# Which operand stands and which moves in a graph convolution's edge sums

## The chip, the cores and the metric

The kernel runs on one core of a Trainium2 chip. A core has five engines, each with an instruction stream of its own: TensorE (matrix products; PE in the profile, and PEld for its loading of the operand that stands in the array), VectorE (DVE), ScalarE (ACT), GpSimd (POOL) and SyncE (SP, which here only issues DMAs). They wait for each other through semaphores. The metric is the time of one execution on the device, in microseconds (us).

## What is computed

The program is a graph network with 10000 nodes, 512 features and 5000 edges: a normalised graph convolution of three layers, a routed feed-forward part with 32 experts, an attention over the edges, and a second routed feed-forward part. Only the graph convolution is touched. For each of its three layers:

```python
mu = jnp.mean(x, axis=0)
var = jnp.var(x, axis=0)
x = (x - mu) * jax.lax.rsqrt(var + EPS) * gamma[i] + beta[i]
h = x * src_norm
agg = jax.ops.segment_sum(h[src], dst, num_segments=N) * dst_norm
x = jax.nn.relu(agg @ W[i] + b[i])
```

A row of `agg` is a weighted sum of gathered rows, one for each edge into a node. The edges are sorted by their destination, so 128 edges in a row make a tile, and the sum over a tile is a product with a 128x128 matrix that holds the weights of the edges (`adj`).

## The kernel before

The edges, padded to 5120, are 40 tiles of 128 rows (`ET` = 40). `gcn_layer` is called three times, once for each layer, and each call is a phase with a barrier at its end. All engines go through the same 40 tiles, each in its own stream of steps. A list of stages sets the order: an entry `(lag, f)` means that in step s the engine does the work `f` for tile s - lag, and the entries of the list are done from left to right. `tiles` makes this a hardware loop over groups of four steps (`R` = 4), with the first and last steps written out.

- **GpSimd** gathers the 512 features of the 128 source rows of a tile into `xt` by an indirect DMA (lines 714 and 717). In layer 0, where the rows have to be normalised first, `root` raises the variance to the power -1/2 and makes the shift (lines 723 and 726).
- **VectorE** in layer 0 takes the statistics of each gathered row (`stats`, lines 134 to 137). In all layers `lower` (line 881) takes the rest that the rounding of the sums leaves, `lower_carry` (line 890) the rest of a carried row, `differ` (line 900) the relu, and in layers 0 and 1 `add` (lines 906 and 907) sums for the next layer's moments.
- **ScalarE** in layer 0 normalises the rows (`norm`, line 797). `heighten` (line 803) copies the sums from PSUM, rounded, `stage_w` (line 809) copies a small matrix of weights, `carry` (line 813) a row, and `sq_diff` (lines 818 and 819) prepares the moments.
- **TensorE** has three stages in a step: `project` for tile s - lag, 12 products with 512 columns each (lines 772 to 774), which multiply the sums by the weights in a high and a low part; `aggregate` (line 760), the edge sums; and `close` (line 782), one product with 33 rows, which ends the accumulation that `project` began.

`aggregate` makes the sums turned, features by edges, since `project` needs them as the standing operand: for each block of 128 features the gathered rows stand in the array, and `adj` moves through it as 128 columns. Each of these fp32 products is two passes in the profile, so there are eight in a tile. Each output of 128x512 is a bank of PSUM, and `psA` has four banks.

`project_c` (line 750), called once in `aggregate` after the third tile, multiplies a vector by the layer's weights; from its result VectorE makes a row in `lower_row` (lines 865 to 867), a DMA spreads it (line 699), and the first `close` waits for that.

In the rows, `gcn_` names are tiles of the layer's phase (`gcn_psZ` is `psZ`), and `two_` those of the last phase.

Of the kernel before, what the change touches and what calls it, by code (L numbers as in the profile page):

```python
# [15 lines left out]
P = 128  # L16
# [64 lines left out]
def tiles(eng, n, stages, ring=2):  # L81
# [7 lines left out]
    def step(s, r):  # L89
        for lag, f in stages:  # L90
            if not isinstance(s, int) or 0 <= s - lag < n:
                f(s - lag, (r - lag) % ring)
# [7 lines left out]
    for s in range(max(start, stop), n + most):  # L100
        step(s, s)


# [535 lines left out]
def gcn_layer(nc, g, layer, source, place, first, total, square, last, rows):  # L639
# [10 lines left out]
    with Phase(nc, f"gcn{layer}") as ph:  # L650
# [18 lines left out]
        rstd = ph.sb("rstd", [P, R])  # L669
        shift = ph.sb("shift", [P, R])  # L670
        agg_hi = ph.sb("agg_hi", [P, R, C, P], F32R)
        agg_lo = ph.sb("agg_lo", [P, R, C, P], F32R)
# [5 lines left out]
        psV = ph.ps("psV", [P, 512])  # L678
        psA = ph.ps("psA", [P, R, 512])
        psZ = ph.ps("psZ", [P, 2, 512])  # L680
# [5 lines left out]
                                              "projected", "carry_high", "carried", "differed", "squared", "added"))  # L686
        high, low, vparts, w_high, w_low = (ph.sem(n) for n in ("high", "low", "vparts", "w_high", "w_low"))
        zeroed, zero_stored, waited = ph.sem("zeroed"), ph.sem("zero_stored"), ph.sem("waited")
        block = ph.block()
# [50 lines left out]
        def _(pe):  # L740
# [12 lines left out]
            def aggregate(s, j):  # L753
                if first:
                    at_least(pe, normed, s, 0)
                else:
                    landed(pe, landed_x, s, j, R)
                at_least(pe, low, s, R)
                for h in range(C):
                    mm = pe.matmul(psA[:, j, h * P:(h + 1) * P], xn[:, j, h * P:(h + 1) * P], g.adj[:, tile(s), :],  # L760
                                   start=True, stop=True)
                mm.then_inc(aggregated, 1)
                if isinstance(s, int) and s == R - 2:
                    project_c()

            def project(s, j):
# [9 lines left out]
            def close(s, j):  # L776
# [5 lines left out]
                pe.matmul(psZ[:, j % 2, :], ws[:, j, :], vb[:, :], start=False, stop=True).then_inc(projected, 1)  # L782
            tiles(pe, ET, [(L + 3, project), (L, aggregate), (L + 3, close)], R)

        @block.scalar
        def _(act):
# [7 lines left out]
            def norm(s, j):  # L794
# [3 lines left out]
                    .then_inc(normed, 1)  # L798

            def heighten(s, j):  # L800
                at_least(act, aggregated, s, 0)
                at_least(act, projected, s, R)
                act.copy(agg_hi[:, j, :, :].rearrange("p c l -> p (c l)"), psA[:, j, :]).then_inc(high, 1)
                if isinstance(s, int) and s == 0:
                    raise_weights()
# [9 lines left out]
            def sq_diff(s, j):  # L815
# [4 lines left out]
                    .then_inc(squared, 1)  # L820
            tiles(act, ET, [(L + 4, carry)] + ([(1, norm)] if first else []) + [(L + 1, heighten), (L + 1, stage_w)]
                  + ([] if last else [(L + 5, sq_diff)]), R)

        @block.vector
        def _(v):
# [52 lines left out]
            def lower(s, j):  # L878
                at_least(v, high, s, 0)
                at_least(v, projected, s, R)  # L880
                v.tensor_tensor(agg_lo[:, j, :, :].rearrange("p c l -> p (c l)"), psA[:, j, :],
                                agg_hi[:, j, :, :].rearrange("p c l -> p (c l)").bitcast(F32), ALU.subtract).then_inc(low, 1)
# [20 lines left out]
            def add(s, j):  # L903
# [3 lines left out]
                v.tensor_tensor(square[:, :], square[:, :], dsq[:, j, :], ALU.add).then_inc(added, 1)  # L907
            tiles(v, ET, ([] if last else [(L + 6, add)]) + [(L + 4, lower_carry), (L + 4, differ), (L + 1, lower)]
                  + ([(0, stats)] if first else []), R)
# [1435 lines left out]
```

## Time and profile before

| What | Time |
|---|---|
| median of 3 runs | 3929.25 us (3929.16 to 3936.58) |
| the profiled execution | 3931.07 us |
| its span | 3929.4 us |
| TensorE busy | 3238.0 us, 82% of the span |
| VectorE busy | 2492.0 us, 63% |
| ScalarE busy | 1346.3 us, 34% |
| GpSimd busy | 1235.9 us, 31% |
| line 760, all passes of layers 1 and 2 | 640 passes |
| line 760, all passes of layer 0 | 320 passes |

The shares are averages over very different phases; the three layers of the graph convolution lie between 348 and 932 us of the span. Spans of groups of instructions overlap, since a pass of TensorE is counted until its results are out, while the next one has begun. So the distance from one start to the next tells more of a stream than the mean duration of one. A timeline merges neighbouring instructions of a line: x8 means eight of them, with the time from the first start to the last end.

### The profile page before, as it was taken

The page shows a single profiled execution, that of the slowest core. Times are in us where ns is not written, and L with a number is a line of the kernel's source. Part 1 is how long each engine was busy: PE and PEld are TensorE (multiplying, and loading weights), DVE is VectorE, ACT ScalarE, POOL GpSimd, SP SyncE. Part 2 cuts the span into 40 slices and gives each one's busy share as a digit, 9 for nine tenths or more (in the row PEclk, how much of TensorE's full clock was granted, in tenths as well). Part 3 has the DMA queues.
Part 4 walks back from the last instruction along what each step waited for, and adds up shares of the span by engine and source line. Part 5 has one row for each costly group of instructions (what it writes and reads, how often), then busy time and mean ns, then how long its engine had stood idle before and what let it go on. Part 6 is the DMA issues. An engine that isn't in the chain of part 4 may idle for free. (4 is left out here: it accounts for less than half of the span.)

```text
span 3929.4 us, 61612 instructions
## 1 busy us (share of the span) xinstructions
PE 3238.0 (82%) x18274; PEld 2735.7 (70%) x18275; DVE 2492.0 (63%) x5781; ACT 1346.3 (34%) x2520; POOL 1235.9 (31%) x1606
## 2 busy tenths in 40 slices
PE   6845889997774117999999999999779992969999
PEld 1213667776773107999999999999658882857766
DVE  7855877645676874545445444544278886957776
ACT  4633655421111004444444444444211111114443
POOL 4752532223551002232332322322123320025552
PEclk9977999997555558999999999999889995989999
DMA  4313323335993015544444445444221211146663
GB/s 154 101 25 106 106 91 123 102 123 182 302 304 114 0 22 143 143 104 137 140 99 134 117 126 142 106 132 112 50 87 53 59 43 42 64 121 147 158 158 103
DMA packets 250358, 449.57 MB, mean 114 GB/s; under 512 B 65632, under 2 KB 71073, under 8 KB 249591
## 3 DMA queue, kind: packets, MB, share of 16 engines
q1 hardware_dynamic: 176425, 280.66, 21.8%
q0 software_dynamic: 62368, 145.38, 17.0%
q10 hardware_dynamic: 11318, 20.54, 1.4%
q8 instruction: 119, 1.95, 0.2%
q14 instruction: 128, 1.05, 0.1%
HBM read 319.38 MB, written 126.83 MB: 114 GB/s over the span
## 5 line engine op out<-in xcount | busy, mean ns | idle before, releaser
L1432 PE MATMUL experts_psU<-experts_x_hi,experts_up_hi 128*128 128x312 f32 (+1 forms) x1408 | 442.1, 314 | 21.7 <-issue 15.3
L1461 PE MATMUL experts_psY<-experts_hid_hi,experts_dn_hi 128*128 128x312 f32 (+1 forms) x1408 | 439.3, 312 | 0.0
L1433 PE MATMUL experts_psU<-experts_x_lo,experts_up_hi 128*128 128x312 f32 (+1 forms) x1408 | 435.9, 310 | 0.0
L1434 PE MATMUL experts_psU<-experts_x_hi,experts_up_lo 128*128 128x312 f32 (+1 forms) x1408 | 434.8, 309 | 0.0
L1462 PE MATMUL experts_psY<-experts_hid_lo,experts_dn_hi 128*128 128x312 f32 (+1 forms) x1408 | 431.6, 307 | 0.0
L1463 PE MATMUL experts_psY<-experts_hid_hi,experts_dn_lo 128*128 128x312 f32 (+1 forms) x1408 | 430.1, 305 | 0.0
L1391 POOL DMA_INDIRECT experts_xg<-xn,experts_token_i x96 | 123.2, 1283 | 664.3 <-DVE experts_token_i L1558 644.7
L1597 DVE TENSOR_TENSOR experts_hid_lo<-experts_hid,experts_hid_hi 128x312 fp32r<-128x312 f32 (+1 forms) x352 | 161.3, 480 | 250.7 <-ACT experts_hid L1524 250.7
L1522 ACT ACTIVATE experts_hid_hi<-experts_psU,experts_bup 128x312 fp32r<-128x312 f32 (+1 forms) x352 | 183.3, 521 | 319.2 <-PE experts_psU L1434 317.4
L1432 PEld LDWEIGHTS experts_psU<-experts_x_hi,experts_up_hi 128*128 128x128 f32 (+1 forms) x1408 | 264.4, 188 | 23.2 <-issue 20.5
L1589 DVE TENSOR_TENSOR experts_dn_lo<-experts_dn_raw,experts_dn_hi 128x1536 fp32r<-128x1536 f32 (+1 forms) x128 | 207.9, 1624 | 98.3 <-ACT experts_dn_hi L1500 98.2
L1462 PEld LDWEIGHTS experts_psY<-experts_hid_lo,experts_dn_hi 128*128 128x128 f32 (+1 forms) x1408 | 265.7, 189 | 0.0
L1463 PEld LDWEIGHTS experts_psY<-experts_hid_hi,experts_dn_lo 128*128 128x128 f32 (+1 forms) x1408 | 265.5, 189 | 0.0
L1461 PEld LDWEIGHTS experts_psY<-experts_hid_hi,experts_dn_hi 128*128 128x128 f32 (+1 forms) x1408 | 265.1, 188 | 0.0
L1433 PEld LDWEIGHTS experts_psU<-experts_x_lo,experts_up_hi 128*128 128x128 f32 (+1 forms) x1408 | 264.6, 188 | 0.0
L1434 PEld LDWEIGHTS experts_psU<-experts_x_hi,experts_up_lo 128*128 128x128 f32 (+1 forms) x1408 | 264.3, 188 | 0.0
L772 PE MATMUL gcn_psZ<-gcn_wa_hi,gcn_agg_hi 128*128 128x512 f32 x480 | 201.0, 419 | 7.4 <-DVE gcn_diff L900 7.4
L1584 DVE TENSOR_TENSOR experts_x_lo<-experts_psT,experts_x_hi 128x416 fp32r<-128x416 f32 x96 | 56.7, 590 | 233.0 <-ACT experts_x_hi L1495 233.0
L1500 ACT CAST experts_dn_hi<-experts_dn_raw 128x1536 fp32r<-128x1536 f32 (+1 forms) x128 | 175.9, 1374 | 56.8 <-PE experts_psY L1463 45.6
L1694 PE MATMUL score_psP<-score_w_hi,score_x_hi 128*128 128x512 f32 x480 | 194.4, 405 | 0.0
L1402 POOL DMA_INDIRECT x<-experts_y,experts_token_i x96 | 157.8, 1644 | 109.2 <-DVE experts_y L1576 81.8
L1695 PE MATMUL score_psP<-score_w_lo,score_x_hi 128*128 128x512 f32 x480 | 190.5, 397 | 0.0
(402 smaller groups left out, 8117.8 us busy)
## 6 DMA issues: line engine op xcount, KB each, us to landing
experts_dn_raw<-in_L_ffn_W_down SPq DMA_DIRECT2D x96, 768.0 KB, 4.6
conv<-gcn_diff SPq DMA_DIRECT2D x120, 256.0 KB, 2.9
experts_up_raw<-in_L_ffn_W_up SPq DMA_DIRECT2D x32, 682.5 KB, 8.5
index_xt<-in_x SPq DMA_DIRECT2D x78, 256.0 KB, 2.7
route_xt<-in_x SPq DMA_DIRECT2D x78, 256.0 KB, 5.0
x<-route_xt SPq DMA_DIRECT2D x78, 256.0 KB, 4.5
xn<-route_xn ACTq DMA_DIRECT2D x78, 256.0 KB, 4.7
two_xt<-x SPq DMA_DIRECT2D x78, 256.0 KB, 2.8
```

Of the source, the lines that this page charges most:

```text
L772: pe.matmul(psZ[:, j % 2, :], agg_hi[:, j, h, :], wa_hi[:, h, :], start=(h == 0), stop=False)
L1432: pe.matmul(acc, up_hi[:, c, cols], x_hi[:, c, :], start=(c == 0), stop=False)
L1433: pe.matmul(acc, up_hi[:, c, cols], x_lo[:, c, :], start=False, stop=False)
L1434: mm = pe.matmul(acc, up_lo[:, c, cols], x_hi[:, c, :], start=False, stop=(c == C - 1))
L1461: pe.matmul(acc, dn_hi[0:w, m, cols], hid_hi[0:w, m, :], start=(m == 0), stop=False)
L1462: pe.matmul(acc, dn_hi[0:w, m, cols], hid_lo[0:w, m, :], start=False, stop=False)
L1463: mm = pe.matmul(acc, dn_lo[0:w, m, cols], hid_hi[0:w, m, :], start=False, stop=(m == M - 1))
L1500: act.copy(dn_hi[:, batch[k][0]:batch[k][-1] + 1, :], dn_raw[:, k % 2, 0:len(batch[k]), :])\
L1522: act.activation(hid_hi[0:width[m], m, :], psU[0:width[m], m % U, 0:K], ACT.Silu, bias=bup[0:width[m], bass.ds(e // GR, 1), m])
L1589: v.tensor_tensor(dn_lo[:, ms, :], dn_raw[:, k % 2, 0:len(batch[k]), :], dn_hi[:, ms, :], ALU.subtract).then_inc(dn_low, 1)
L1694: pe.matmul(acc, hi, w_hi[:, n, c, :], start=(c == 0), stop=False)
L1695: pe.matmul(acc, hi, w_lo[:, n, c, :], start=False, stop=False)
```

## The change

The edge sums are made the other way round. `adj` now stands in the array and the gathered rows move through it, 512 columns in one product, into two new banks `psG`. The sums are then edges by features. ScalarE copies them to SBUF (`copy_rows`), and TensorE turns the four blocks of 128 features (`turn`) into `psA`, which has two banks now instead of four. From there on all is as before, but `heighten`, `stage_w` and `lower` come one step later in their lists. TensorE's steps are written out in full, without the hardware loop.

```diff
+def written_out(n, stages, ring):
+    for s in range(n + max(lag for lag, _ in stages)):
+        for lag, f in stages:
+            if 0 <= s - lag < n:
+                f(s - lag, (s - lag) % ring)
...
+        agg = ph.sb("agg", [P, 2, D])
...
-        psA = ph.ps("psA", [P, R, 512])
+        psG = ph.ps("psG", [P, 2, 512])
+        psA = ph.ps("psA", [P, 2, 512])
...
-                at_least(pe, low, s, R)
-                for h in range(C):
-                    mm = pe.matmul(psA[:, j, h * P:(h + 1) * P], xn[:, j, h * P:(h + 1) * P], g.adj[:, tile(s), :],
-                                   start=True, stop=True)
-                mm.then_inc(aggregated, 1)
+                at_least(pe, copied, s, 2)
+                pe.matmul(psG[:, j % 2, :], g.adj[:, tile(s), :], xn[:, j, :], start=True, stop=True).then_inc(aggregated, 1)
                 if isinstance(s, int) and s == R - 2:
                     project_c()
+
+            def turn(s, j):
+                at_least(pe, copied, s, 0)
+                at_least(pe, low, s, 2)
+                for h in range(C):
+                    mm = pe.transpose(psA[:, j % 2, h * P:(h + 1) * P], agg[:, j % 2, h * P:(h + 1) * P], g.ident[:, :])
+                mm.then_inc(turned, 1)
...
-            tiles(pe, ET, [(L + 3, project), (L, aggregate), (L + 3, close)], R)
+            written_out(ET, [(L + 3, project), (L, aggregate), (L + 1, turn), (L + 3, close)], R)
...
+            def copy_rows(s, j):
+                at_least(act, aggregated, s, 0)
+                at_least(act, turned, s, 2)
+                act.copy(agg[:, j % 2, :], psG[:, j % 2, :]).then_inc(copied, 1)
+
             def heighten(s, j):
-                at_least(act, aggregated, s, 0)
+                at_least(act, turned, s, 0)
                 at_least(act, projected, s, R)
-                act.copy(agg_hi[:, j, :, :].rearrange("p c l -> p (c l)"), psA[:, j, :]).then_inc(high, 1)
+                act.copy(agg_hi[:, j, :, :].rearrange("p c l -> p (c l)"), psA[:, j % 2, :]).then_inc(high, 1)
...
-            tiles(act, ET, [(L + 4, carry)] + ([(1, norm)] if first else []) + [(L + 1, heighten), (L + 1, stage_w)]
+            tiles(act, ET, [(L + 4, carry)] + ([(1, norm)] if first else []) + [(L + 1, copy_rows), (L + 2, heighten), (L + 2, stage_w)]
                   + ([] if last else [(L + 5, sq_diff)]), R)
...
-            tiles(v, ET, ([] if last else [(L + 6, add)]) + [(L + 4, lower_carry), (L + 4, differ), (L + 1, lower)]
+            tiles(v, ET, ([] if last else [(L + 6, add)]) + [(L + 4, lower_carry), (L + 4, differ), (L + 2, lower)]
                   + ([(0, stats)] if first else []), R)
```

In each step of TensorE there stood, between the products of `project` (lines 772 to 774) and the one of `close` (line 782), the four products of `aggregate`:

```order
L772 MATMUL gcn_psZ<-gcn_wa_hi,gcn_agg_hi 128x512
L773 MATMUL gcn_psZ<-gcn_wa_lo,gcn_agg_hi 128x512
L774 MATMUL gcn_psZ<-gcn_wa_hi,gcn_agg_lo 128x512
L760 MATMUL gcn_psA<-gnn_adj,gcn_xn 128x128 x4
L782 MATMUL gcn_psZ<-gcn_vb,gcn_ws 128x512
L772 MATMUL gcn_psZ<-gcn_wa_hi,gcn_agg_hi 128x512
L773 MATMUL gcn_psZ<-gcn_wa_lo,gcn_agg_hi 128x512
L774 MATMUL gcn_psZ<-gcn_wa_hi,gcn_agg_lo 128x512
```

Now there are one product of 512 columns (line 771) and four turned blocks (line 779); `project` has the lines 788 to 790 and `close` line 798:

```order
L788 MATMUL gcn_psZ<-gcn_wa_hi,gcn_agg_hi 128x512
L789 MATMUL gcn_psZ<-gcn_wa_lo,gcn_agg_hi 128x512
L790 MATMUL gcn_psZ<-gcn_wa_hi,gcn_agg_lo 128x512
L771 MATMUL gcn_psG<-gcn_xn,gnn_adj 128x512
L779 MATMUL gcn_psA<-all_ident,gcn_agg 128x128 x4
L798 MATMUL gcn_psZ<-gcn_vb,gcn_ws 128x512
L788 MATMUL gcn_psZ<-gcn_wa_hi,gcn_agg_hi 128x512
L789 MATMUL gcn_psZ<-gcn_wa_lo,gcn_agg_hi 128x512
```

On either side one tile's sums are between the two, but the turned blocks belong to the tile before that of line 771. On ScalarE a step of layer 0 had, after the normalising of a tile (line 797), the rounding of another's sums (line 803):

```order
L797 ACTIVATE gcn_xn<-gcn_xt,gcn_shift,gcn_rstd 128x512
L803 CAST gcn_agg_hi<-gcn_psA 128x512
L809 COPY gcn_ws<-gnn_wsum 33x128
L818 ACTIVATE gcn_headed<-gcn_diff,gnn_head 128x512
L819 ACTIVATE gcn_dsq<-gcn_diff,gnn_head 128x512
L813 CAST gcn_vb<-gcn_psZ 1x512
```

Now the copy of line 819 stands between the normalising (line 813) and the rounding (line 824):

```order
L813 ACTIVATE gcn_xn<-gcn_xt,gcn_shift,gcn_rstd 128x512
L819 COPY gcn_agg<-gcn_psG 128x512
L824 CAST gcn_agg_hi<-gcn_psA 128x512
L830 COPY gcn_ws<-gnn_wsum 33x128
L839 ACTIVATE gcn_headed<-gcn_diff,gnn_head 128x512
L840 ACTIVATE gcn_dsq<-gcn_diff,gnn_head 128x512
L834 CAST gcn_vb<-gcn_psZ 1x512
```

All that follows the copy in the step is moved behind it, the rounding of line 824 first. At the start of each layer TensorE had three tiles' sums and then `project_c` (line 750) ahead of the first `project`:

```order
L760 MATMUL gcn_psA<-gnn_adj,gcn_xn 128x128 x12
L750 MATMUL gcn_psV<-gnn_w,gcn_c 1x512 x4
L772 MATMUL gcn_psZ<-gcn_wa_hi,gcn_agg_hi 128x512
L773 MATMUL gcn_psZ<-gcn_wa_lo,gcn_agg_hi 128x512
L774 MATMUL gcn_psZ<-gcn_wa_hi,gcn_agg_lo 128x512
```

Now the blocks of the first tile are turned between the second and the third sum, and those of the second tile after `project_c` (now line 762):

```order
L771 MATMUL gcn_psG<-gcn_xn,gnn_adj 128x512 x2
L779 MATMUL gcn_psA<-all_ident,gcn_agg 128x128 x4
L771 MATMUL gcn_psG<-gcn_xn,gnn_adj 128x512
L762 MATMUL gcn_psV<-gnn_w,gcn_c 1x512 x4
L779 MATMUL gcn_psA<-all_ident,gcn_agg 128x128 x4
L788 MATMUL gcn_psZ<-gcn_wa_hi,gcn_agg_hi 128x512
L789 MATMUL gcn_psZ<-gcn_wa_lo,gcn_agg_hi 128x512
L790 MATMUL gcn_psZ<-gcn_wa_hi,gcn_agg_lo 128x512
```

So the second tile's turned sums come after `project_c`, and not before it.

## Rows read from the trace of the kernel before

**Rows 1.** Stretches of layers 0, 1, 2 and the last phase: busy time, then granted clock.

```profile
core 0: us, PE busy (x) PEld busy (x) DVE busy (x) ACT busy (x) POOL busy (x), PEclk, DMA share, GB/s
400.00:520.00 120.00, 106.26 (x511) 82.99 (x511) 104.60 (x196) 78.23 (x149) 61.77 (x97) 1.00 0.34 106
590.00:730.00 140.00, 140.00 (x690) 111.43 (x689) 104.22 (x164) 81.56 (x165) 34.58 (x60) 1.00 0.38 120
780.00:920.00 140.00, 140.00 (x685) 111.43 (x686) 64.95 (x99) 41.26 (x99) 34.59 (x60) 1.00 0.36 118
3600.00:3800.00 200.00, 198.43 (x1000) 140.34 (x1000) 152.24 (x717) 82.18 (x241) 103.72 (x161) 1.00 0.67 157
```

**Rows 2.** Timeline of TensorE, one step of layer 1: start, us, engine, line, output<-inputs.

```profile
602.59 1.05 PE L760 MATMUL gcn_psA<-gnn_adj,gcn_xt 128*128 x8
603.58 0.50 PE L782 MATMUL gcn_psZ<-gcn_vb,gcn_ws 33*128 33x512 f32 x1
604.01 0.50 PE L772 MATMUL gcn_psZ<-gcn_wa_hi,gcn_agg_hi 128*128 128x512 f32 x1
...
607.85 0.50 PE L782 MATMUL gcn_psZ<-gcn_vb,gcn_ws 33*128 33x512 f32 x1
```

**Rows 3.** Waits in layer 1, whole stretch 590 to 730 us: total, times, longest.

```profile
POOL gcn_idx L714 <- PE gcn_psA L760: 69.3, 30, 2.4
ACT gcn_vb L813 <- PE gcn_psZ L782: 58.9, 33, 1.8
```

**Rows 4.** Lines 760 and 750 on TensorE, each pass: duration min/median/max in ns.

```profile
L760 PE MATMUL gcn_psA<-gnn_adj,gcn_xt x640: 270/275/582, 563.2 to 920.8; 128*128 x112, 128*128 128x128 f32 x48
...
L750 PE MATMUL gcn_psV<-gnn_w,gcn_c x24: 590/592/777, 354.7 to 761.6; 128*1 128x512 f32 x24
```

**Rows 5.** Timeline of TensorE in the last phase, where fp32 blocks are turned.

```profile
3602.61 0.66 PE L2094 MATMUL two_psT<-all_ident,two_xn 128*128 128x128 f32 x4
3603.10 0.38 PE L2128 MATMUL two_psS<-all_ident,two_scaled 128*128 128x128 f32 x2
3603.32 0.27 PE L2129 MATMUL two_psS<-all_ident,two_scaled 128*24 128x128 f32 x1
```

**Rows 6.** Timeline of layer 0, the loop through three engines.

```profile
441.68 0.15 DVE L137 TENSOR_SCALAR gcn_mv<-gcn_mv 128x1 f32<-128x1 f32 x1
...
441.93 1.08 POOL L723 TENSOR_TENSOR gcn_rstd<-gcn_mv,all_minus_half 128x1 f32<-128x1 f32 x1 [1.44 <-DVE gcn_mv L137]
...
443.22 0.26 POOL L726 TENSOR_SCALAR gcn_shift<-gcn_mv,gcn_rstd 128x1 f32<-128x1 f32 x1 [0.21 <-POOL gcn_rstd L723]
...
443.51 0.81 ACT L797 ACTIVATE gcn_xn<-gcn_xt,gcn_shift,gcn_rstd 128x512 f32<-128x512 f32 x1 [1.72 <-POOL gcn_shift L726]
...
444.23 0.56 ACT L803 CAST gcn_agg_hi<-gcn_psA 128x512 fp32r<-128x512 f32 x1
...
444.70 0.30 ACT L809 CAST gcn_ws<-gnn_wsum 33x128 fp32r x1
...
444.83 0.69 DVE L881 TENSOR_TENSOR gcn_agg_lo<-gcn_psA,gcn_agg_hi 128x512 fp32r<-128x512 f32 x1 [0.22 <-ACT gcn_agg_hi L803]
...
446.81 1.04 POOL L723 TENSOR_TENSOR gcn_rstd<-gcn_mv,all_minus_half 128x1 f32<-128x1 f32 x1 [1.33 <-DVE gcn_mv L137]
```

**Rows 7.** Timeline of TensorE in layer 0, the closing product of three steps.

```profile
448.87 0.46 PE L782 MATMUL gcn_psZ<-gcn_vb,gcn_ws 33*128 33x512 f32 x1 [0.22 <-DVE gcn_vb L890]
...
453.67 0.46 PE L782 MATMUL gcn_psZ<-gcn_vb,gcn_ws 33*128 33x512 f32 x1 [0.19 <-DVE gcn_vb L890]
...
459.04 0.46 PE L782 MATMUL gcn_psZ<-gcn_vb,gcn_ws 33*128 33x512 f32 x1 [0.82 <-DVE gcn_vb L890]
```

**Rows 8.** Timeline of the start of layer 1.

```profile
569.25 0.09 PEld L750 LDWEIGHTS gcn_psV<-gnn_w,gcn_c 128*1 128x1 f32 x2 [0.22 <-issue]
...
573.45 0.67 DVE L865 COPY gcn_v<-gcn_psV 1x512 f32<-1x512 f32 x1
...
577.96 0.46 PE L782 MATMUL gcn_psZ<-gcn_vb,gcn_ws 33*128 33x512 f32 x1 [1.06 <-issue]
```

More of the change, by code:

```diff
@@ L687, in gcn_layer @@
         high, low, vparts, w_high, w_low = (ph.sem(n) for n in ("high", "low", "vparts", "w_high", "w_low"))
+        copied, turned = ph.sem("copied"), ph.sem("turned")
         zeroed, zero_stored, waited = ph.sem("zeroed"), ph.sem("zero_stored"), ph.sem("waited")
@@ L880, in lower @@
                 at_least(v, projected, s, R)
-                v.tensor_tensor(agg_lo[:, j, :, :].rearrange("p c l -> p (c l)"), psA[:, j, :],
+                v.tensor_tensor(agg_lo[:, j, :, :].rearrange("p c l -> p (c l)"), psA[:, j % 2, :],
                                 agg_hi[:, j, :, :].rearrange("p c l -> p (c l)").bitcast(F32), ALU.subtract).then_inc(low, 1)
```

## The prediction

> **What bounds the kernel now.** I began with the busy time of each engine by stretch, since the change lies in three phases with different loads. In layers 1 and 2 TensorE is busy without a gap, 140.00 of 140.00 us, at the full granted clock of 1.00, while no other engine comes above 104 [rows 1]. In layer 0 it is busy 106.26 of 120 us, and VectorE nearly as long, 104.60 [rows 1]. Two bounds, then, and the timeline has to say what each is.
>
> In layer 1 one `close` follows the other by 607.85 - 603.58 = 4.27 us [rows 2], and the waits say who follows whom: GpSimd's next gather waits 69.3 us for TensorE, ScalarE's carried row 58.9 us [rows 3]. TensorE waits for nobody, so what is added to its stream is paid in full, and what is taken away is gained in full, until another engine is last. ScalarE has 81.56 us of work in 140 us of layer 1 [rows 1], so a copy of half a microsecond in a step of over 4 us finds room.
>
> In layer 0 `close` follows `close` by 4.80 us, and by 5.37 once in four steps, where the loops of the other engines turn [rows 7]. TensorE waits for VectorE there, up to 0.82 us [rows 7]. But VectorE waits too, 0.22 us for ScalarE's rounding; ScalarE waits 1.72 us for GpSimd's shift; GpSimd waits 1.44 us for VectorE's statistics [rows 6]. That is a closed loop: statistics, power and shift, `norm`, `heighten`, `lower`, the next statistics. It starts at line 723 at 441.93 and is there again at 446.81, 4.88 us later [rows 6]. No engine is full; the loop is the bound.
>
> **The change, part by part.**
>
> *TensorE's step, layers 1 and 2.* Removed are eight passes of 128 columns: seven distances in 1.05 - 0.275 us make 0.111 us each [rows 2, 4], 0.89 us in all. Their loads of the standing operand lie beneath the passes. Added is a product of two passes of 512 columns. The trace has no such pass with 128 standing columns, but one with a single column, line 750: it lasts 0.592 us against 0.275 us for 128 columns [rows 4], so 384 more columns take 0.317 us, and 512 take 0.42 us. The same line's eight passes give (3.78 - 0.59) / 7 = 0.46 us from start to start [rows 8], as the upper end. I take 0.43, since the first of the two comes from the medians: 0.86 us for a product, a gain of 0.03, with bounds from a gain of 0.05 to a loss of 0.03.
>
> Added too are four turned blocks. In the last phase an fp32 block of 128x128 is turned in a single pass; six of them lie between 3602.61 and 3603.32 [rows 5], 0.118 us each, and the last two of these 0.11 us each. I take 0.11: 0.44 us in a step. The step becomes 4.27 - 0.03 + 0.44 = 4.68 us. Between the first `close` and the last of a layer there are 36 sums and 37 turns: 37 x 0.44 - 36 x 0.03 = 15.2 us for each of layers 1 and 2. Does anything wait beyond that? `turn` in step s needs ScalarE's copy of the same tile. ScalarE does it right after `carry`, about 1.2 us into TensorE's step (two copies of 0.56 us, as in rows 6), and TensorE comes to it only after twelve products and the wide sum, 3.6 us in. So it doesn't wait. Four banks of `psA` have become two, but `lower` of tile s - 2 has been waited for by `project` already.
>
> A change of operands could also leave a load uncovered: from `close`, with its 33 rows, to line 772 there are 0.43 us, while the twelve products of `project` take (4.27 - 0.99 - 0.43) / 12 = 0.24 us each [rows 2]. Turned blocks have all 128 rows, and the blocks of lines 2094 and 2128 follow each other without such a gap [rows 5], so I put it at nothing; if it came twice in a step, it would be 0.1 us each, 7 us in a layer.
>
> The Trainium skill, in "TensorE: Matmul & The Clock Gate" (Terms), has a transpose mode that is four times faster for fp32. The rows don't bear that out: a turned block takes 0.11 us against 0.22 us for a narrow product of two passes [rows 2, 5], half and not a quarter. By the page's rule a block would be 0.055 us, and the sum for layers 1 and 2 some 16 us smaller.
>
> *The written-out steps of TensorE.* TensorE is busy 140.00 of 140.00 us inside the hardware loop [rows 1], so the loop costs it nothing that could be saved. Nothing for either side.
>
> *ScalarE's copy in layer 0.* It stands between `norm` and `heighten`, on the loop. Its price is the distance that a copy of 128x512 from PSUM takes there: 444.70 - 444.23 = 0.47 us [rows 6], with the wait for the sums long fulfilled; I take 0.48. ScalarE's idle 1.72 us ahead of `norm` doesn't hide it, as the copy comes after `norm` in the list. So a step of 4.80 becomes 5.28. TensorE, with 4.68 of its own, is now covered by this loop, and the turned blocks cost nothing here. In every fourth step there are 0.57 us more from the turning of the loops [rows 7]. This may lie beside the longer loop, or stay on it, so that the price is between -0.09 and 0.48 us; I take 0.3. Some 34 tiles are normalised after the first `close`, 26 in plain steps and 8 in such: 26 x 0.48 + 8 x 0.3 = 14.9 us. When the last tile is normalised TensorE is behind by the wait for the copy and has one more tile to turn: 1 us.
>
> *The start of each layer.* Before, the second tile's sums were rounded beside `project_c`, and VectorE could begin the row at 573.45 [rows 8]. Now `turn` of the second tile stands behind `project_c`, which runs from 569.25 for 3.78 us, to 573.03 [rows 8]. Then come the turn (0.44 and its last results, 0.2), the rounding (0.56) and `lower` (0.69) [rows 6] until VectorE comes to line 865, at about 574.9: 1.5 us later, and 0.3 more for the turn that stands ahead of `project_c`. The row's DMA and the first `close`, at 577.96 with 1.06 us of idle time before it [rows 8], go with it; `project` and the next sums fill the gap but don't shorten it. So 1.8 us for each of layers 1 and 2. In layer 0 the rounding moves one turn of the loop back as well, since `norm` stands ahead of it: at least 1.8, at most a whole turn of 4.8 us; I take 3.3.
>
> *Sum.* Layer 0: 3.3 + 14.9 + 1.0 = 19.2. Layers 1 and 2: 2 x (15.2 + 1.8) = 34.0. Together 53 us. The profiled execution would go from 3931.1 to 3984 us; it is 1.8 us above the median, so the forecast is 3929.25 + 53, about **3983 us**, 1.4% slower. No other phase is touched.
>
> **The rivals.**
>
> A. *Layer 0 hides its copy.* The power of line 723 takes 1.08 us next to VectorE's additions; if the later rounding parted the two and it ran in half the time, the loop would get its 0.48 us back. For it speaks that this loop has slack on every engine; against it, that additions start on the heels of the statistics before and after, as both are earlier in the loop. Layer 0 would then cost the start and end alone, 4 us: 3968 us.
>
> B. *A turned block is cheaper than in the last phase*, 0.055 us instead of 0.11: layers 1 and 2 lose 74 x 0.22 = 16 us less, 3967 us. The Trainium skill's rule above would be this case. [rows 5] speak against it.
>
> C. *Loads are uncovered* at the wide sum and at the first turned block, 0.1 us each in 74 steps: 15 us more, 3998 us. For it speaks the gap behind `close` [rows 2], against it that all operands here have 128 rows.
>
> D. *The clock falls.* The granted clock is 1.00 in all stretches of [rows 1], also in the last phase with its seven turned blocks in a row [rows 5]. Were it halved in layer 0, where TensorE will be idle longest, a step of 4.68 would become some 9 us instead of 5.28: 34 x 3.7 = 126 us more, 4109 us. The Trainium skill says on the same page (Part 4) that a turn doesn't count as TensorE being busy; the last phase at 1.00 does not bear that out for such a mixture.
>
> E. *Faster.* TensorE, in layers 1 and 2, streams rows past one standing `adj` in a single pass at the pace of `project`'s products, 0.24 us for 512 columns. Then the wide sum saves 0.65 us in place of 0.03, and with blocks of 0.055 us, 0.44 us of every step are gained: 72 x 0.65 - 74 x 0.22 = 31 us, against 23 for layer 0 and the starts: 3921 us. It decides from 0.57 us on for wide sum and turned blocks together. The two passes of line 750 [rows 4] speak against it.
>
> **How the numbers follow.** My forecast has 0.73, A 0.06, B 0.06, C 0.09, D 0.02, E 0.04. The range is 3964 to 4000: it takes in A, B and C, and the forecast's own bounds, 2 x 37 x 0.03 us for the wide sum and from -3 to 1.5 us for every fourth step of layer 0. A measurement of this kernel can tell about 0.2%, 8 us, from no change. E is half a gain beyond that and half within: faster 0.02, same 0.02, slower 0.96.
>
> **What would show it.** Right: `close` follows `close` by 4.68 us in layers 1 and 2, with TensorE busy throughout, and by 5.28 in layer 0, where it now waits for ScalarE's copy; line 723 comes round in 5.3 us; the four blocks take 0.44 us; line 865 of before begins 1.5 to 2 us later after `project_c`. Wrong: a step of layers 1 and 2 under 4.5 us (B, E) or above 4.85 (C), layer 0 still at 4.80 (A), a granted clock under 1.00 in the steady part of a layer (D).

## The result, and the profile after

The changed kernel takes 3986.09 us (median of 3 runs, 3979.76 to 3988.44) against 3929.25 us before: a ratio of 1.0138, with a 95% interval of 1.0124 to 1.0152. That is 57 us slower; the forecast's sum was 53. The span of the profiled execution went from 3929.4 to 3984.4 us, by 55.0.

The closing product of each tile (line 782 before, 798 now) marks the steps, 40 in a layer. Its starts divide the 55 us up:

| | before | after | difference |
|---|---|---|---|
| first closing product of layer 0, from the span's start | 365.68 | 369.02 | +3.34 |
| layer 0, first to last | 185.94 | 203.07 | +17.13 |
| from there to the first of layer 1 | 26.34 | 26.66 | +0.32 |
| layer 1, first to last | 164.08 | 179.29 | +15.21 |
| from there to the first of layer 2 | 25.04 | 27.78 | +2.74 |
| layer 2, first to last | 164.10 | 179.30 | +15.20 |
| from there to the end | 2998.2 | 2999.3 | +1.1 |

The three layers with their starts account for 53.9 of the 55.0 us. The last row is work that the change doesn't touch, and in the ten profiles shown here it lasted between 2987.0 and 2999.3 us. So the length of a layer can be read to a tenth or two of a microsecond, and a total only to several.

The busy times by stretch, as in [rows 1], for layers 0, 1 and 2 (TensorE, its loads, VectorE, ScalarE, GpSimd, then the granted clock):

```profile
400.00:520.00 120.00, 110.37 (x423) 69.98 (x423) 94.98 (x177) 81.52 (x157) 56.63 (x89) 1.00 0.31 97
610.00:750.00 140.00, 140.00 (x569) 96.57 (x568) 97.27 (x150) 88.53 (x180) 39.83 (x61) 1.00 0.34 113
830.00:970.00 140.00, 140.00 (x570) 96.75 (x568) 59.05 (x90) 51.71 (x120) 32.18 (x55) 1.00 0.33 109
```

TensorE is still busy for all 140 us in layers 1 and 2 and still the bound, at the full clock. In layer 0 it went from 106.26 to 110.37 us of 120, and VectorE from 104.60 down to 94.98: less is done in the same time, and no engine is fuller than TensorE's 92%. TensorE's timeline in layer 1, which answers to [rows 2]:

```profile
644.19 1.02 PE L771 MATMUL gcn_psG<-gcn_xt,gnn_adj 128*128 128x512 f32 x2
645.05 0.60 PE L779 MATMUL gcn_psA<-all_ident,gcn_agg 128*128 128x128 f32 x4
645.58 0.50 PE L798 MATMUL gcn_psZ<-gcn_vb,gcn_ws 33*128 33x512 f32 x1
...
650.27 0.50 PE L798 MATMUL gcn_psZ<-gcn_vb,gcn_ws 33*128 33x512 f32 x1
```

`close` follows `close` by 650.27 - 645.58 = 4.69 us, where it was 4.27. Between line 771 and line 798 there are 1.39 us, where line 760 took 0.99: 0.86 for the wide sum and 0.53 for the four blocks, which include 0.1 us that stood ahead of line 782 too. GpSimd and ScalarE wait for TensorE, as in [rows 3]:

```profile
POOL gcn_idx L726 <- PE gcn_psG L771: 83.1, 32, 4.5
ACT gcn_vb L834 <- PE gcn_psZ L798: 56.1, 32, 2.9
```

In layer 0 the loop of [rows 6] now has the copy in it (lines 735, 813, 824 and 902 are what 723, 797, 803 and 881 were; 819 is new):

```profile
440.26 1.00 POOL L735 TENSOR_TENSOR gcn_rstd<-gcn_mv,all_minus_half 128x1 f32<-128x1 f32 x1 [1.82 <-DVE gcn_mv L146]
...
441.77 0.81 ACT L813 ACTIVATE gcn_xn<-gcn_xt,gcn_shift,gcn_rstd 128x512 f32<-128x512 f32 x1 [1.65 <-POOL gcn_shift L738]
...
442.50 0.56 ACT L819 COPY gcn_agg<-gcn_psG 128x512 f32<-128x512 f32 x1
...
442.96 0.59 ACT L824 CAST gcn_agg_hi<-gcn_psA 128x512 fp32r<-128x512 f32 x1
...
443.11 0.42 PEld L779 LDWEIGHTS gcn_psA<-all_ident,gcn_agg 128*128 128x128 f32 x4 [1.03 <-ACT gcn_agg L819]
...
443.58 0.69 DVE L902 TENSOR_TENSOR gcn_agg_lo<-gcn_psA,gcn_agg_hi 128x512 fp32r<-128x512 f32 x1 [0.71 <-ACT gcn_agg_hi L824]
...
445.56 0.57 POOL L735 TENSOR_TENSOR gcn_rstd<-gcn_mv,all_minus_half 128x1 f32<-128x1 f32 x1 [1.82 <-DVE gcn_mv L146]
```

Line 735 starts at 440.26 and again at 445.56, 5.30 us later; it was 4.88 in [rows 6]. Line 819 stands between the normalising and the rounding, and takes 442.96 - 442.50 = 0.46 us there. TensorE turns the blocks (line 779) only when the copy is done. The steps, as in [rows 7]:

```profile
449.40 0.50 PE L798 MATMUL gcn_psZ<-gcn_vb,gcn_ws 33*128 33x512 f32 x1
...
454.68 0.50 PE L798 MATMUL gcn_psZ<-gcn_vb,gcn_ws 33*128 33x512 f32 x1
...
459.97 0.50 PE L798 MATMUL gcn_psZ<-gcn_vb,gcn_ws 33*128 33x512 f32 x1
```

5.28 and 5.29 us, in place of 4.80. The power, its shift and the normalising, in the step between the first two of these:

```profile
451.19 0.57 POOL L735 TENSOR_TENSOR gcn_rstd<-gcn_mv,all_minus_half 128x1 f32<-128x1 f32 x1 [1.84 <-DVE gcn_mv L146]
...
451.97 0.75 POOL L738 TENSOR_SCALAR gcn_shift<-gcn_mv,gcn_rstd 128x1 f32<-128x1 f32 x1 [0.21 <-POOL gcn_rstd L735]
...
452.76 0.81 ACT L813 ACTIVATE gcn_xn<-gcn_xt,gcn_shift,gcn_rstd 128x512 f32<-128x512 f32 x1 [1.62 <-POOL gcn_shift L738]
```

And the waits of 400 to 530 us:

```profile
PEld gcn_psA L779 <- ACT gcn_agg L819: 27.9, 25, 1.5
DVE gcn_agg_lo L902 <- ACT gcn_agg_hi L824: 14.4, 24, 0.7
```

TensorE's wait for `carry`'s rest has gone; it waits for ScalarE's copy instead, in 25 steps, and VectorE waits 14.4 us for the rounding. The start of layer 1, as in [rows 8]:

```profile
588.79 0.09 PEld L762 LDWEIGHTS gcn_psV<-gnn_w,gcn_c 128*1 128x1 f32 x2 [0.76 <-DVEq L872]
...
592.32 0.66 PE L779 MATMUL gcn_psA<-all_ident,gcn_agg 128*128 128x128 f32 x4
...
594.24 0.67 DVE L886 COPY gcn_v<-gcn_psV 1x512 f32<-1x512 f32 x1
```

The blocks of the second tile (line 779) come after the products of line 762 indeed, and `lower` and the row after them.

### The profile page after: what moved, and what is told of

Same layout as the page of the kernel before. It is cut to its first block and busy times, and to the rows that moved or that the text cites. A ratio compares the mean times of both kernels' runs of the same rounds, so it can differ in the third digit from the quotient of the medians.

```text
span 3984.4 us, 61309 instructions
## 1 busy us (share of the span) xinstructions
PE 3294.4 (83%) x18035; PEld 2710.6 (68%) x18035; DVE 2493.9 (63%) x5781; ACT 1405.0 (35%) x2640; POOL 1241.3 (31%) x1606
```

## The experiments

All are compared with the runs of the kernel before on the same chip, whose median was 3927.05 us for the first four and 3925.44 us for the last four. The lengths of layers are from first to last closing product, as in the table.

### The copy ahead of the normalising

```diff
-            tiles(act, ET, [(L + 4, carry)] + ([(1, norm)] if first else []) + [(L + 1, copy_rows), (L + 2, heighten), (L + 2, stage_w)]
+            tiles(act, ET, [(L + 4, carry), (L + 1, copy_rows)] + ([(1, norm)] if first else []) + [(L + 2, heighten), (L + 2, stage_w)]
```

> The changed kernel, with ScalarE's copy of the wide sums listed ahead of the normalising instead of behind it; nothing else is moved. My theory: in layer 0 the copy stood on the loop statistics - power - normalising - rounding - lower; ahead of the normalising it falls into ScalarE's idle 1.65 us and off the loop. So a plain step of layer 0 goes from 5.28 back to 4.80 us, with the steps at the loops' turning about 5.4, and the time between the first and last closing product of layer 0 from 203.1 to about 189 us; layers 1 and 2 keep 4.69 us. Total about 3972 us. Rival 1 (layer 0 got longer because ScalarE has more work, wherever it stands): no change, 5.28. Rival 2 (layer 0 got longer because TensorE turns blocks there): no change either, since they are still turned.

It took 3963.67 us, a ratio of 1.0092 [1.0075, 1.0109] to the kernel before. Layer 0 fell from 203.07 to 185.42 us, layer 1 stayed at 179.29 and layer 2 at 179.31. ScalarE's rows in layer 0:

```profile
442.88 0.56 ACT L834 CAST gcn_vb<-gcn_psZ 1x512 fp32r<-1x512 f32 x1
...
443.34 0.57 ACT L819 COPY gcn_agg<-gcn_psG 128x512 f32<-128x512 f32 x1
...
445.04 0.81 ACT L813 ACTIVATE gcn_xn<-gcn_xt,gcn_shift,gcn_rstd 128x512 f32<-128x512 f32 x1 [1.13 <-POOL gcn_shift L738]
...
445.76 0.56 ACT L824 CAST gcn_agg_hi<-gcn_psA 128x512 fp32r<-128x512 f32 x1
```

The copy (819) now follows `carry` (834) and lies in ScalarE's idle time, and between the normalising (813) and the rounding (824) there is nothing. From the thirteenth step on the plain steps are 4.8 us again (two of them 4.94 and 4.95), and those at the loops' turning 5.11 to 5.13. The whole price of layer 0's steps came from the place of one copy in ScalarE's list, since the copy and the turned blocks are still made. Layer 0 was nearly 4 us shorter than the 189 expected: the steps at the turning were put at 5.4, and the steps from the sixth to the twelfth, which took 4.64 to 5.41 us in the kernel before, took TensorE's own 4.69. The total was put at 3972 us and came out 8 lower; of these, the untouched part behind the layers makes 6 (2993.3 us, where it was 2999.3 in the changed kernel).

### The operands exchanged, and nothing else

```diff
-                for h in range(C):
-                    mm = pe.matmul(psA[:, j, h * P:(h + 1) * P], xn[:, j, h * P:(h + 1) * P], g.adj[:, tile(s), :],
-                                   start=True, stop=True)
-                mm.then_inc(aggregated, 1)
+                pe.matmul(psA[:, j, :], g.adj[:, tile(s), :], xn[:, j, :], start=True, stop=True).then_inc(aggregated, 1)
...
-            tiles(pe, ET, [(L + 3, project), (L, aggregate), (L + 3, close)], R)
+            written_out(ET, [(L + 3, project), (L, aggregate), (L + 3, close)], R)
```

> The kernel before, with TensorE's steps written out and the operands of the edge sums exchanged, and nothing else: no copy, no turned blocks. The sums reach the projection unturned, so that part of the computation is changed. My theory: two passes of 512 columns (0.43 us each) in place of eight of 128 (0.111 us each) are worth 0.03 us, so the step of layers 1 and 2 goes from 4.27 to 4.24-4.25 us, layer 0 stays at 4.80. Rival E of the prediction (the wide sum in one pass at 0.24 us): 3.6 us in a step of layers 1 and 2. Rival C (an uncovered load at the wide sum): 4.35 us.

It took 3922.16 us in one run. Layer 0 is 185.88 us, layers 1 and 2 are 163.26 each, 0.82 less than before. The closing products in layer 1:

```profile
641.64 0.49 PE L788 MATMUL gcn_psZ<-gcn_vb,gcn_ws 33*128 33x512 f32 x1
...
645.89 0.49 PE L788 MATMUL gcn_psZ<-gcn_vb,gcn_ws 33*128 33x512 f32 x1
...
650.15 0.49 PE L788 MATMUL gcn_psZ<-gcn_vb,gcn_ws 33*128 33x512 f32 x1
```

The steps are 4.25 and 4.26 us. So the exchange that the change is about is worth 0.02 us in a step. TensorE had no idle time for its loads to begin with [rows 1], and a pass of 512 columns costs about as much (0.43 us) as four of 128 (0.44). The loads were thus no price that the exchange could save. No gap appeared at the wide sum and no single pass, so rival E falls, and C as far as the wide sum goes. The other half of C, a gap at the first turned block, falls with the step of 4.69 us in the changed kernel: 4.25 and four blocks at 0.11.

### Each block turned twice

```diff
-                for h in range(C):
-                    mm = pe.transpose(psA[:, j % 2, h * P:(h + 1) * P], agg[:, j % 2, h * P:(h + 1) * P], g.ident[:, :])
+                for h in range(2 * C):
+                    mm = pe.transpose(psA[:, j % 2, h % C * P:(h % C + 1) * P], agg[:, j % 2, h % C * P:(h % C + 1) * P],
+                                      g.ident[:, :])
```

> The changed kernel, with each of the four blocks turned twice in every tile, into the same place: eight turned blocks in place of four. My theory: 0.44 us more in every step of layers 1 and 2, 4.69 to 5.13 us, so 16 us for each of the two layers. In layer 0 TensorE's own step would be 5.13 us, still below the loop of 5.28 us, so its plain steps stay at 5.28 to 5.35 us and the layer gains at most 3 us. Together about 35 us, 4020 us. Rival (layer 0 is bound by TensorE after the change): a plain step of layer 0 grows by 0.44 us to 5.72.

It took 4014.80 us in one run. In layer 1:

```profile
640.40 1.04 PE L779 MATMUL gcn_psA<-all_ident,gcn_agg 128*128 128x128 f32 x8
641.36 0.49 PE L799 MATMUL gcn_psZ<-gcn_vb,gcn_ws 33*128 33x512 f32 x1
...
646.49 0.49 PE L799 MATMUL gcn_psZ<-gcn_vb,gcn_ws 33*128 33x512 f32 x1
```

The step is 5.13 us, 0.44 more than with four blocks. A block costs 0.11 us, and rival B falls. Layers 1 and 2 grew by 16.3 us each, as expected. The total was put at 4020 us and is 5 lower, and the part behind the layers was 6.7 us shorter here (2992.6 us). Layer 0 is 203.13 us, 0.06 more than before this edit, though TensorE has 160 more blocks to turn in it. TensorE's share of layer 0, as in [rows 1]:

```profile
430.00:500.00 70.00, 68.86 (x300) 46.67 (x300) 55.85 (x104) 47.56 (x91) 32.80 (x52) 1.00 0.31 98
```

In layer 0 TensorE is busy 68.86 of 70 us and yet not the bound: its step of 5.13 us still fits beneath the loop of 5.29. A share of 98% doesn't make a bound where the other 2% are a wait in every step.

### The kernel before with TensorE's steps written out

```diff
-            tiles(pe, ET, [(L + 3, project), (L, aggregate), (L + 3, close)], R)
+            written_out(ET, [(L + 3, project), (L, aggregate), (L + 3, close)], R)
```

> The kernel before, with TensorE's steps written out in full and nothing else. My theory: no change, 4.27 to 4.28 us a step in layers 1 and 2, 4.80 in plain steps of layer 0, total within 4 us of the kernel before. Rival (the hardware loop or the longer program costs something): more than 0.02 us in a step, or idle time of TensorE that names the issue of instructions.

It took 3925.04 us in one run, with layers of 186.05, 164.08 and 164.08 us against 185.94, 164.08 and 164.10. The written-out steps cost and give nothing. Since TensorE's loop is gone there and every fourth step of layer 0 is as long as before (5.37 us), the stall of those steps isn't its own. That it comes from the loops of the other engines is inferred from its period of four steps; no run took those away.

### The copy alone, in the kernel before

```diff
+            def copy_rows(s, j):
+                at_least(act, aggregated, s, 0)
+                at_least(act, copied, s, 2)
+                act.copy(agg[:, j % 2, :], psA[:, j, :]).then_inc(copied, 1)
...
-            tiles(act, ET, [(L + 4, carry)] + ([(1, norm)] if first else []) + [(L + 1, heighten), (L + 1, stage_w)]
+            tiles(act, ET, [(L + 4, carry)] + ([(1, norm)] if first else []) + [(L + 1, copy_rows), (L + 1, heighten), (L + 1, stage_w)]
```

> The kernel before, with one more copy on ScalarE between the normalising and the rounding, of the same sums into SBUF, read by nobody; narrow products, nothing turned. My theory: the copy alone makes layer 0's price: plain steps 5.28 us, first to last closing product 202 to 203 us instead of 186; layers 1 and 2 stay at 4.27 to 4.28 us, as ScalarE has room there. Total 17 to 19 us above the kernel before. Rival (it takes TensorE's turned blocks as well): layer 0 stays near 186 us.

It took 3944.97 us in one run. Layer 0 is 203.46 us long, as in the changed kernel (203.07), and layers 1 and 2 are 164.09 and 164.10, as before. ScalarE's part of the loop:

```profile
440.31 0.81 ACT L799 ACTIVATE gcn_xn<-gcn_xt,gcn_shift,gcn_rstd 128x512 f32<-128x512 f32 x1 [1.62 <-POOL gcn_shift L728]
...
441.03 0.56 ACT L805 COPY gcn_agg<-gcn_psA 128x512 f32<-128x512 f32 x1
...
441.49 0.59 ACT L810 CAST gcn_agg_hi<-gcn_psA 128x512 fp32r<-128x512 f32 x1
```

The copy (line 805) moves the rounding (810) from 0.72 to 1.18 us behind the normalising (799). One instruction of half a microsecond, whose result nobody reads, makes 17.5 us in layer 0, where the whole change makes 17.1, and nothing in the other layers.

One thing differs from the changed kernel. TensorE is less busy here, 58.82 of 70 us between 430 and 500 us against 64.57, and twice in the steady part of layer 0 its granted clock fell below 1.00. These stretches show it, with the mean clock of each, 0.83, ahead of the DMA share:

```profile
420.00:430.00 10.00, 8.45 (x33) 6.60 (x33) 7.83 (x15) 6.20 (x13) 4.78 (x8) 0.83 0.34 105
490.00:500.00 10.00, 9.68 (x39) 7.61 (x40) 8.08 (x16) 6.69 (x14) 4.80 (x8) 0.83 0.33 105
```

Each time a step of 6.11 or 6.12 us was followed by one of 4.43 or 4.42, where two plain steps of the loop take 10.6, so hardly anything of it was left in the length of the layer.

### Copy, rounding and weights all ahead of the normalising

```diff
-            tiles(act, ET, [(L + 4, carry)] + ([(1, norm)] if first else []) + [(L + 1, copy_rows), (L + 2, heighten), (L + 2, stage_w)]
+            tiles(act, ET, [(L + 4, carry), (L + 1, copy_rows), (L + 2, heighten), (L + 2, stage_w)] + ([(1, norm)] if first else [])
```

> The changed kernel, with ScalarE's copy, its rounding and the copy of the small weights all ahead of the normalising in layer 0. My theory: TensorE's own 4.69 us and VectorE's 4.6 us are the bounds then; the mean step of layer 0 goes from 4.88 us (copy alone ahead) to about 4.80, 3 us less than with the copy alone ahead, some 37 us above the kernel before minus these 3. Rival (a loop is left through TensorE's turned blocks): no better than with the copy alone ahead, or worse.

It took 3950.48 us, 1.0063 [1.0047, 1.0078] of the kernel before. Layer 0 is 180.86 us long:

```profile
453.87 0.50 PE L798 MATMUL gcn_psZ<-gcn_vb,gcn_ws 33*128 33x512 f32 x1
...
458.55 0.50 PE L798 MATMUL gcn_psZ<-gcn_vb,gcn_ws 33*128 33x512 f32 x1
```

Its steps are 4.68 us, TensorE's own, and TensorE is busy 70.00 of 70 us between 430 and 500. No stall in every fourth step is to be seen. Expected were 3 us less than with the copy alone ahead; the medians differ by 13. Layer 0 itself gave 4.6, and its first closing product came at 363.29 us instead of 368.88, 5.6 sooner; most of the rest lies in the untouched part behind the layers. The 5.6 us were not foreseen. One of them is no gain of the order, as layer 0's first normalising began at 346.94 instead of 347.95 us. The other 4.6 bear out the step on layer 0's start: with the copy alone ahead the second rounding waits for one more normalising than in the kernel before, and the row with it. With the rounding ahead too it began at 357.34 us instead of 363.03.

### The row's products behind the second tile's blocks

```diff
                 pe.matmul(psG[:, j % 2, :], g.adj[:, tile(s), :], xn[:, j, :], start=True, stop=True).then_inc(aggregated, 1)
-                if isinstance(s, int) and s == R - 2:
-                    project_c()
...
                 mm.then_inc(turned, 1)
+                if s == R - 3:
+                    project_c()
```

> The changed kernel, with the four products that make the row of each layer (line 762) put behind the turned blocks of the second tile instead of ahead of them. My theory of the layers' starts: the blocks of the second tile, held back behind these products, delay the row. In layer 2 VectorE's line 886 begins 1.1 us sooner, and the first closing product too; in layer 1 only 0.2 us, as VectorE's own weights (line 881, to 593.42) are then last; in layer 0 nothing, since the second rounding waits for the normalising. Steps unchanged. Total about 1.3 us less, within noise, so it is read from the trace. Rival (the starts got longer for another reason, the copy or the clock): no change in layer 2.

It took 3972.89 us in one run. The first `close` of layer 2 came 26.30 us after the last of layer 1, where it was 27.78 in the changed kernel: 1.5 sooner. The one of layer 1 came 27.07 us after layer 0, where it was 26.66, 0.4 later; layer 0 was 203.04 long and began at 368.91. The start of layer 2 there:

```profile
795.85 0.60 PE L777 MATMUL gcn_psA<-all_ident,gcn_agg 128*128 128x128 f32 x4
...
796.38 0.09 PEld L762 LDWEIGHTS gcn_psV<-gnn_w,gcn_c 128*1 128x1 f32 x2 [0.17 <-issue]
...
800.01 0.68 DVE L886 COPY gcn_v<-gcn_psV 1x512 f32<-1x512 f32 x1
```

The blocks (777) are turned at 795.85, the products of line 762 follow, and the row (886) begins at 800.01 right behind them. In the changed kernel the same place was:

```profile
795.77 0.09 PEld L762 LDWEIGHTS gcn_psV<-gnn_w,gcn_c 128*1 128x1 f32 x2 [1.04 <-issue]
...
799.29 0.42 PEld L779 LDWEIGHTS gcn_psA<-all_ident,gcn_agg 128*128 128x128 f32 x4 [0.86 <-issue]
...
801.22 0.67 DVE L886 COPY gcn_v<-gcn_psV 1x512 f32<-1x512 f32 x1
```

Here line 886 waits for the blocks of 799.29, their rounding and `lower`. So in layer 2 the order behind `project_c` is what delays the row, as the prediction had it: from the start of the products to the row there are 3.63 us here and 5.45 there. In layer 1 the gain of 0.2 us was not to be seen. Line 886 there came at 594.50, behind line 762, which ran from 590.86 instead of 588.79. The three sums ahead of it took longer, 4.17 us for the first two and 1.91 for the third, where they took 3.73 and 1.02 in the changed kernel. Between 580 and 590 us the granted clock was 0.50 here and 0.65 there, and single starts differ by that. So one run doesn't decide the order's effect in layer 1.

### The rounding ahead of the normalising, in the kernel before

```diff
-            tiles(act, ET, [(L + 4, carry)] + ([(1, norm)] if first else []) + [(L + 1, heighten), (L + 1, stage_w)]
+            tiles(act, ET, [(L + 4, carry), (L + 1, heighten), (L + 1, stage_w)] + ([(1, norm)] if first else [])
```

> The kernel before, with ScalarE's rounding of the sums and the copy of the small weights listed ahead of the normalising in layer 0, instead of behind it. My theory: this cuts the loop through three engines, since the rounding no longer waits for the normalising. VectorE is the next bound, with 4.6 us of work in a step (from the rounding's rest at 440.02 to the end of its relu at 444.61) and its stall at the turning of the loops. So layer 0's steps go from 4.80 and 5.37 to about 4.62 and 5.2 us, 4.93 to 4.77 on average, 5 to 7 us in all, 0.15%; layers 1 and 2 are unchanged. Rival (the loop isn't what bounds layer 0 before, VectorE is already full): nothing changes. Rival 2 (the rounding comes earlier, the normalising later, and the gather's normalised rows are then last): slower, up to 0.7 us a step, 25 us.

It took 3913.92 us (median of 5 runs), 0.9966 [0.9952, 0.9979] of the kernel before: faster than both kernels. Layers 1 and 2 are 164.09 us each as before, and layer 0 fell from 185.94 to 172.97. VectorE's `lower` (881) and ScalarE's rounding (803) in layer 0:

```profile
441.44 0.68 DVE L881 TENSOR_TENSOR gcn_agg_lo<-gcn_psA,gcn_agg_hi 128x512 fp32r<-128x512 f32 x1
...
442.85 0.57 ACT L803 CAST gcn_agg_hi<-gcn_psA 128x512 fp32r<-128x512 f32 x1
...
444.92 0.81 ACT L797 ACTIVATE gcn_xn<-gcn_xt,gcn_shift,gcn_rstd 128x512 f32<-128x512 f32 x1 [1.30 <-POOL gcn_shift L726]
...
445.93 0.68 DVE L881 TENSOR_TENSOR gcn_agg_lo<-gcn_psA,gcn_agg_hi 128x512 fp32r<-128x512 f32 x1
```

`lower` comes every 4.49 us, and nothing is noted in front of it: the rounding at 442.85 is long done when `lower` of 445.93 needs it. The loop is cut, and VectorE is the bound of the plain steps: its operations follow each other, 63.88 of 70 us between 430 and 500. Layer 0 gave 13 us where 5 to 7 were expected. The plain steps are 4.52 us and not 4.62, because I had counted VectorE's last operation to its end, and the next one starts some 0.1 us before that; at the turning of the loops a step takes 4.98 and not 5.2. And nearly half of the 13 us lies in the first ten steps, for which the expectation had only the average: the first took 4.23 us instead of 6.98, and the sixth to the tenth 4.27 to 4.36 instead of 4.64 to 5.10.

## Why the prediction was right

The prediction said 3983 us in a range of 3964 to 4000; measured were 3986. Its terms add up to 53.2 us, and the three layers with their starts cost 53.9. That these agree to a microsecond is partly luck: the steps and the end of layer 0 were put 1.2 us too low and the start of layer 2 0.9, the start of layer 1 1.5 too high. By its own steps:

**TensorE's step in layers 1 and 2** was to be 4.68 us, 15.2 us in a layer. It is 4.69, and 15.21 and 15.20. The exchange of the operands was put at a gain of 0.03 us; alone it gives 0.02. That rested on a row of another shape, line 750 with a single standing column: passes of 512 columns last 592 ns there, and so do those of line 771 in the changed kernel. The turned blocks were put at 0.11 us each from the last phase, and measured by doubling them they cost 0.44 us for four. The rule of the Trainium skill that would have made them half as long as that ("TensorE: Matmul & The Clock Gate", Terms) isn't borne out by the 0.11 us; the 16 us that rival B would save are not there.

**The written-out steps** were put at nothing, and alone they give nothing.

**The copy in layer 0** was put at 0.48 us in a plain step, 5.28 us altogether. From 420 us on the plain steps are 5.26 to 5.31, but for two of 5.42 and 5.43, and both ways of showing it, the copy alone and the copy moved ahead, give or take away all of it. Rival A, that the loop would take the copy in, fell with that. Half of what it supposed did happen: in many plain steps the power now takes 0.57 us instead of 1.00 to 1.08. But then the shift behind it takes 0.68 to 0.75 us, where it took 0.26, and from the power's start to the normalising there are 452.76 - 451.19 = 1.57 us, as before (443.51 - 441.93 = 1.58 in [rows 6]). For the steps where the loops turn I took 0.3 us more, between -0.09 and 0.48; they went from 5.37 to 5.70, by 0.33. Steps and end of layer 0 together were to cost 15.9 us, and cost 17.1. The missing microsecond lies in the plain steps: there were 27 of them before the end and not 26, and they grew by 0.51 us on average, since some in the kernel before were shorter than 4.80 (4.64 to 4.75) and some in the changed kernel longer than 5.28 (up to 5.43). The tiles were also counted as if the loop held from the start, but the second to the fifth step went from 4.28 to 4.69 us at TensorE's own pace. That made the sum too high there and not too low, by 0.07 us a step.

**The turned blocks are covered in layer 0**: with twice as many its length changes by 0.06 us.

**The starts** were put at 3.3, 1.8 and 1.8 us. They are 3.34, 0.32 and 2.74: the sum of the last two is 3.1 instead of 3.6. In layer 0 the mechanism is as it was told. The second rounding stood behind the fourth normalising before, and stands behind the fifth now, 3.3 us later. In the kernel before:

```profile
359.83 0.56 ACT L803 CAST gcn_agg_hi<-gcn_psA 128x512 fp32r<-128x512 f32 x1
```

and in the changed kernel:

```profile
363.15 0.59 ACT L824 CAST gcn_agg_hi<-gcn_psA 128x512 fp32r<-128x512 f32 x1
```

The size was the middle between 1.8 and a whole turn of 4.8 us, so it is luck that it came out to 0.04 us. The luck is greater still, since the layer's first normalising began 0.57 us sooner in the changed kernel (347.09 instead of 347.66): counted from there, the first closing product came 3.9 us later. In the other layers the mechanism is seen best in layer 2. In the kernel before, the row there began as soon as the products had ended:

```profile
758.62 0.09 PEld L750 LDWEIGHTS gcn_psV<-gnn_w,gcn_c 128*1 128x1 f32 x2
...
762.52 0.67 DVE L865 COPY gcn_v<-gcn_psV 1x512 f32<-1x512 f32 x1
```

From the products' start to the row there were 762.52 - 758.62 = 3.9 us, and in the changed kernel 801.22 - 795.77 = 5.45, 1.55 more: the turn, its rounding and `lower`, for which the prediction had 1.5. In layer 1 it went from 573.45 - 569.25 = 4.20 [rows 8] to 594.24 - 588.79 = 5.45, 1.25 more and so under the 1.5 to 2 us that the prediction named as its sign. What varies besides is when the products begin. In layer 1 that was 11.4 us after the layer's first instruction on TensorE before (569.25 - 557.83) and 10.5 after (588.79 - 578.31), with a granted clock of 0.52 between 560 and 570 us before and 0.65 between 580 and 590 after; in layer 2 it was 10.4 before (758.62 - 748.24) and 11.5 after (795.77 - 784.26), at 0.63 between 750 and 760 and 0.53 between 785 and 796. I had taken 0.3 us more for both. A single number for the start of a layer is good to a microsecond at best, as long as the granted clock goes up and down there. This is the term that the forecast had wrong for layer 1: the products were to begin 0.3 us later, and began 0.9 sooner; with the 1.25 us behind them that makes the 0.3 us measured.

**The clock** stayed at 1.00 in the steady part of all layers of the changed kernel, so rival D fell as well. With the copy alone in the kernel before, where TensorE is less busy in layer 0, it had a mean of 0.83 in two stretches of 10 us. The Trainium skill says on the same page (Part 4) that a turn doesn't count as TensorE being busy in the same way; with four blocks in a step of 4.69 us, and with eight in 5.13, the rows show no loss of clock.

## What to carry to other kernels

The time that an engine idles ahead of an instruction doesn't hide work that is listed behind that instruction. Where several engines wait for each other in a circle, the length of that circle can be the step while none of them looks full. Then the order of two entries in one engine's list can matter more than the operations themselves: here half a microsecond behind `norm` cost 17 us in layer 0 and ahead of it nothing, and the rounding moved ahead of it made the kernel before 0.34% faster. Exchanging the standing and the moving operand left the number of columns that stream as it was, 1024 a tile in either order when both passes are counted, and with them the time, to 0.02 us a tile. Whoever has to turn the result afterwards pays for that on an engine that may be full: 0.44 us a tile here.

## What the runs showed that I had not expected

In the changed kernel, moving the rounding ahead also shortened the start of layer 0: the first closing product came at 363.29 us instead of 368.88, and 4.6 of these 5.6 us are the order's doing, as much as in all of the layer's steps together. In the kernel before, the same move left the first closing product where it was, at 365.49 instead of 365.68: the roundings were earlier there too, but the products of `project_c` began at 356.18 instead of 354.74 and took 4.69 us instead of 3.59, and the row waited for them. And the longer step in every fourth place vanished altogether from TensorE's stream in the changed kernel with the rounding ahead: it was 5.11 us with the copy alone ahead, and 4.69, the same as the others, with the rounding ahead as well. In the kernel before with the rounding ahead, where VectorE is the bound, it is still there (4.98 against 4.52).
